# 240 matmuls of the bf16 identity added to TensorE's order in the first two steps of a cross-attention block

## The edit

keep_clock issues n matmuls with the 128x128 bf16 identity as both operands; each starts and stops its own group and writes a PSUM area whose content nobody reads before it is written again. There are seven calls, of 50, 50, 20, 10, 60, 25 and 25 matmuls. The first has the wait for the identities in front, which stood after make_k before. Nothing else is changed.

```diff
+            def keep_clock(out_ap, n):
+
+                for _ in range(n):
+                    mm(out_ap, ident_b[:], ident_b[:], start=True, stop=True, skip_group_check=True)
+
             def first_step(a):
+                pe.wait_ge(idents_ready, 2)
+                keep_clock(scores[:, 0, 0:P], 50)
                 pe.wait_ge(w_split, 1)
                 make_k(a)
-                pe.wait_ge(idents_ready, 2)
+                keep_clock(scores[:, 0, 0:P], 50)
                 turn_z(a)
...
             def second_step(a, b):
 
+                keep_clock(scores[:, 0, 0:P], 20)
                 make_k(a)
+                keep_clock(scores[:, 0, 0:P], 10)
                 turn_z(a)
...
                 first_score(b)
                 make_v(a, 0)
+                keep_clock(bank7[:, 1, 0, :], 60)
                 turn_maxima(b, 0)
                 score(b, 1)
                 make_v(a, 1)
...
                 project(b, 0, a)
                 pe.wait_ge(stacks_set[1], 2)
                 first_score(a)
+                keep_clock(bank4[:, 0, 0:P], 25)
                 project(b, 1, a)
+                keep_clock(bank4[:, 0, 0:P], 25)
                 turn_maxima(a, 0)
                 score(a, 1)
```

## The computation

```python
h = layer_norm(x, ln1_w, ln1_b)
q = h @ q_w + q_b;  k = ctx @ k_w + k_b;  v = ctx @ v_w + v_b     # 16 heads
scores = einsum('bhqd,bhkd->bhqk', q, k) * scale                  # masked
o = softmax(scores) @ v
hidden = o @ cproj_w + cproj_b + x
y = gelu_tanh(layer_norm(hidden, ln2_w, ln2_b) @ fc_w + fc_b) @ proj_w + proj_b
return hidden + y
```

## The kernel as it stood

| | before |
|---|---|
| time, median of 3 runs (lowest, highest) | 260.66 us (259.45, 261.38) |
| the profiled execution: time, span | 260.52 us, 258.7 us |
| mean granted TensorE clock | 0.914 |
| TensorE matmul busy | 229.5 us (89%) |
| VectorE busy | 184.1 us (71%) |
| ScalarE busy | 124.5 us (48%) |
| the chain that ended last, by engine | PE 72%, DVE 15%, issue 6%, DMA 4% |

### One profiled run, no edit

How to read it: one execution, slowest core, us unless ns; L and a number is a source line. 1 busy time by engine, 2 the same in 40 slices (tenths; PEclk the granted TensorE clock), 3 DMA queues, 4 the chain that set the end, 5 groups by cost and what they waited for, 6 DMA issues and landing times.

```text
span 258.7 us, 8205 instructions
## 1 busy us (share of the span) xinstructions
PE 229.5 (89%) x3452; PEld 210.5 (81%) x3452; DVE 184.1 (71%) x379; ACT 124.5 (48%) x269; POOL 92.9 (36%) x104
## 2 busy tenths in 40 slices
PE   0596849967999999899999999999999998799795
PEld 0495838956999899798889899989898997699695
DVE  2998974586369957894689579957994598349661
ACT  3335645223672496149723873387339724442050
POOL 6639532023352156215430644164315311112300
PEclk9959765595799999999999999999999999689999
DMA  6898994003650079309940792089408930100011
GB/s 216 263 291 163 129 178 68 1 5 67 106 117 4 1 184 152 38 4 175 150 47 3 167 169 38 1 167 156 51 3 138 119 34 4 43 0 3 3 41 41
DMA packets 23494, 22.89 MB, mean 88 GB/s; under 512 B 2337, under 2 KB 23201, under 8 KB 23458
## 3 DMA queue, kind: packets, MB, share of 16 engines
q1 hardware_dynamic: 23458, 22.37, 48.2%
HBM read 7.62 MB, written 2.10 MB: 38 GB/s over the span
## 4 chain that ended last, share of the span: by engine, by line
PE 72%; DVE 15%; issue 6%; DMA 4%; ACT 1%; POOL 1%; SPq 0%; ACTq 0%; POOLq 0%; DVEq 0%
PE bank L1026 18%; PE bank L1028 15%; PE bank L1027 15%; PE bank L1101 7%; PE scores L1085 5%; PE scores L1078 4%; PE scores L1056 3%; PE bank L1043 3%; DMA k_stack<-mask_row 2%; DVE recip L821 2%; DVE z L863 1%; DVE g_hi L838 1%; DVE mx L776 1%; PE bank L1164 1%; DMA w_raw_k<-in_k_w 1%
## 5 line engine op out<-in xcount | busy, mean ns | idle before, releaser
L821 DVE RECIPROCAL recip<-bank 128x256 f32<-128x256 f32 x16 | 28.1, 1757 | 22.1 <-PE bank L1101 22.1
L1026 PE MATMUL bank<-z_hi,fc_hi 128*128 128x256 f32 x128 | 38.5, 301 | 0.0
L1026 PE MATMUL bank<-proj_hi,g_hi 128*128 128x256 f32 x128 | 37.3, 291 | 1.0 <-DVE g_lo L840 0.9
L1028 PE MATMUL bank<-z_lo,fc_hi 128*128 128x256 f32 x128 | 36.2, 283 | 0.0
L1027 PE MATMUL bank<-z_hi,fc_lo 128*128 128x256 f32 x128 | 36.2, 283 | 0.0
L1027 PE MATMUL bank<-proj_hi,g_lo 128*128 128x256 f32 x128 | 35.7, 279 | 0.0
L1028 PE MATMUL bank<-proj_lo,g_hi 128*128 128x256 f32 x128 | 35.7, 279 | 0.0
L565 POOL TENSOR_TENSOR o_lo<-o,o_hi 128x256 fp32r<-128x256 f32 x16 | 16.6, 1038 | 40.3 <-ACT o_hi L609 40.3
L616 ACT ACTIVATE fc_raw<-bank,fc_bias 128x256 f32<-128x256 f32 x64 | 26.4, 466 | 5.7 <-PE bank L1028 5.7
L552 POOL TENSOR_TENSOR rs<-ve,power 128x1 f32<-128x1 f32 x16 | 9.0, 566 | 53.7 <-DVE ve L801 53.7
L1026 PEld LDWEIGHTS bank<-z_hi,fc_hi 128*128 128x128 f32 x128 | 24.5, 192 | 1.6
(11 more groups left out here) (114 smaller groups left out, 621.4 us busy)
## 6 DMA issues: line engine op xcount, KB each, us to landing
k_stack<-part_k SPq DMA_DIRECT2D x48, 128.0 KB, 4.4
q_stack<-part_q SPq DMA_DIRECT2D x48, 128.0 KB, 5.5
ctx_in<-in_ctx_t SPq DMA_DIRECT2D x8, 256.0 KB, 5.5
x_in<-in_x SPq DMA_DIRECT2D x8, 256.0 KB, 3.4
out<-y SPq DMA_DIRECT2D x7, 256.0 KB, 2.2
fc_raw<-in_fc_w SPq DMA_DIRECT2D x1, 1024.0 KB, 8.6
proj_raw<-in_proj_w SPq DMA_DIRECT2D x1, 1024.0 KB, 10.9
w_raw_k<-in_k_w SPq DMA_DIRECT2D x1, 256.0 KB, 3.3
```

Source lines behind the costliest of these rows:

```text
L821: ve.reciprocal(recip[:], bank7[:, 1, :, :]).then_inc(recip_made, 1)
L1026: mm(out_ap, a_hi, b_hi, start=first, stop=False, skip_group_check=True)
L1028: return mm(out_ap, a_hi, b_lo, start=False, stop=last, skip_group_check=True)
```

## A guess before measuring

From about 36 to 51 us and 58 to 67 us the chain runs almost only through TensorE, mostly at clock 0.50. Terms: -2.3 - 3 + 0.5 + 0.3 + 1 = -3.5 us, giving 257.0 us, range 253.5 to 261.0.

## Timing with the edit

Change in run time: -1.1%.

| | before | after |
|---|---|---|
| first measurement, median (lowest, highest) | 261.02 us (259.45, 261.79), 4 runs | 257.35 us (256.77, 258.62), 4 runs |
| ratio to before | | 0.9888 (0.9846 to 0.9930) |
| the profiled execution: time, span | 260.52, 258.7 us | 258.62, 256.8 us |
| mean granted clock | 0.914 | 0.947 |
| repeated later, on chip 0, median (lowest, highest) | 260.47 us (258.55, 263.23), 23 runs | 256.47 us (253.04, 259.59), 6 runs |

The change makes the kernel faster: by the ratios 1.1% in the first measurement and 2.3% in the second, by the medians 1.4% and 1.5%.

A forecast was written before the change was run, and what follows sets the result against it.

The forecast's parts named there:

- a high clock behind the filled hole: Dense matmuls where TensorE waits keep the clock high; 36.2 to 51.3 us would shrink by 6 us on TensorE alone.
- The stretch from 36 to 51 us shrinks by 2.3 us: Before the first reciprocal: only about 2.3 us of gain come through, because VectorE finishes proj_lo at 46.6 us.
- The 60 need 4.8 us in a hole of 4.57: TensorE's wait for the maxima: the 60 dummies slightly overrun it, entered in the sum as +0.3 us.
- The first 100 delay the transposes of z by 1 us: Around the first make_k: both groups of 50 delay turn_z by about 1 us, partly swallowed by proj_lo; +0.5 us in sum.
- The last 25 cost 1 to 2 us where no hole is, and the clock gives 3 us after 59.5 us: Next scores' maxima come 2 us later, partly idle anyway, +1 us in sum; the step after 59.53 us gives 3 of 8.5.
- The strongest way to the other side: Clock stays 0.50 in the first 100, turn_z 4 us late, about 263.5 us; slower by over 1% had chance 0.11.

## Looking back

### Why the prediction came close, and where its steps failed

It forecast 257.0 us from 260.7, by a sum of gains at full clock and losses by dummies that overrun their holes; 257.35 us were measured, and 256.47 us in a repetition. The main cause of the gain is the first that the prediction named, a high clock behind the filled hole: **the 60 dummies in the hole ahead of the first turned maxima can keep TensorE's clock at 1.00 behind it, and the stretch from turn_maxima(b, 0) to the first reciprocal then takes 9.07 us instead of 12.73.** With these 60 alone the kernel had a ratio of 0.984 to before (0.980 to 0.987, median 258.64 us against 260.47); with the other 180 and not the 60 it was 0.995 (0.991 to 0.999, median 260.06 us); with the first 130 alone 1.002, with the last 50 alone 0.996, neither apart from 1. By the medians of all executions these gains, 1.8 us and 0.4 us, do not add up to the 4.0 us of all 240 (six executions); no run shows whether that is the scatter or whether the groups help each other. In all four profiles without the 60 the stretch takes 12.73 us; in four of the five with them, or 100 in their place, 9.07 to 9.48.

Step by step:

- **The stretch from 36 to 51 us shrinks by 2.3 us.** The mechanism held, its size and its certainty did not. In the profile of the first measurement the part up to the first reciprocal did not shrink at all (12.72 us), because the clock was 0.50 again from 35 us on. Where the clock held, it gave 3.65 us. The prediction had taken the end of VectorE's proj_lo (46.6 us), the low part of a weight, as fixed. It is not: the chain of waits of the repeated change runs from the turned maxima through ScalarE and GpSimd to it, so a faster TensorE brings it forward as well: it ends 9.2 us after the turned maxima instead of 10.5, and those 1.3 us come on top of the 2.3. So it was in all four profiles in which the clock held (9.2 us), and it was 10.5 us in the five others. That step failed. The chain, from the repetition:

```profile
40.65 0.37 ACT v_bd L642
41.04 0.26 ACT n_t L595
41.30 0.53 ACT ctx_hi L621
41.99 1.26 POOL ctx_lo L460
43.25 0.67 POOL rs L467
43.95 0.74 DVE z L863 x2
44.69 2.20 DVE proj_lo L947
46.88 1.68 DVE recip L821
```

 TensorE is not on this chain from 39.5 us, where ScalarE takes over, to 49.2 us. From turn_maxima at 37.73 us to the end of proj_lo it is 9.2 us (46.89 - 37.73), and it was 10.5 before (46.64 - 36.19). This is also why the clock's fall to 0.59 behind 44 us costs nothing here: the kernel with 100 dummies had 1.00 throughout and took the same 9.08 us. Where the clock fell earlier, at 43 us (the change without its last 25 dummies), the reciprocal waited 0.31 us for TensorE and the stretch took 9.48 us.

- **The 60 need 4.8 us in a hole of 4.57.** At full clock they need 3.52 us, 59 ns each, not the 80 ns that a shift matmul takes, and the hole is not fixed. In the first profile the clock was already 1.00 ahead of it, so make_v ended at 29.2 us instead of 31.6, while VectorE had the maxima ready only 0.75 us earlier; the hole was 6.2 us, 2.69 of it stayed empty, and the clock fell. In the repetition make_q ran at half clock, the same 60 began at 33.78 us, took 3.86 us and ended at 37.6, at the very moment of the maxima, and the clock held. It held too where 1.25 us of the hole stayed empty (the change without its last 25 dummies). The profile of the kernel with 60 alone shows the cost on that side: they began at 35.78 us and the maxima, ready at 38.7 us, waited until 39.23.

- **The first 100 delay the transposes of z by 1 us.** They did not: the transposes began at 12.48 us, and at 12.56 before. The first 50 took 5.51 us, so that make_k began 0.55 us later than before, and the second 50 at full clock took 2.96 us, with 0.63 us of waiting left. The Trainium skill, "TensorE: Matmul & The Clock Gate", section "Wait — 56ns, not 53.3ns?", gives 107 ns cold and 56 ns warm for such matmuls back to back; this trace has 59 ns for the second 50 (2.96 / 50). But heating the first steps is also worth nothing: they run in VectorE's and the DMAs' shadow, and with the first 130 alone the kernel took 261.09 us.

- **The last 25 cost 1 to 2 us where no hole is, and the clock gives 3 us after 59.5 us.** In all five profiles with both groups of 25 the stretch in which they stand, from the first reciprocal to the full step, took 12.0 us, 1.4 more than the 10.61 of before; without the last 25 it was 10.92, so these alone cost 1.07 us, which is the 1 us of the sum. The return, from there to the third reciprocal, was 3.3 us when the clock held (9.97 for 13.30, three profiles), 2.06 in the first profile, where it fell at 62 us, and 0.65 in the profile with 100 in place of the 60. But 13.30 us is not a fixed base: with the first 130 dummies alone, and none in this place, the same stretch took 11.84 us. The prediction also tied this low clock to the 1.92 us wait for the split output; before, the clock still read 1.00 from 56 to 57.5 us, behind that wait, and 0.50 only from 58 us, in the next wait of 1.79 us. The net in times is small: the last 50 alone measured 0.996 of before (0.991 to 1.001).

- **The strongest way to the other side** (the clock stays low in the dummies, 263.5 us) did not happen: the first 50 were cold for the most part (4.57 to 5.51 us in six profiles, 110 ns each in the longest), but the second 50 took 2.96 or 2.97 us in every profile that has them. What can ruin it is a clock that falls elsewhere. With 100 dummies for the 60 the stretch was at full clock in the profile, which took 262.06 us, and one other execution took 263.9 us.

That the predicted time came so near is thus partly luck: an unearned 0.75 us at the start, two costs that were not paid in the profiles of the change (0.5 us for the first 100, 0.3 for the 60) and a gain that comes in some executions and not in others. In the ten executions of the change that were timed in the two measurements, the five with a mean clock of 0.966 or more took 253.0 to 256.8 us, the five with 0.953 or less 257.9 to 259.6. That these are the ones in which the 60 did and did not hold the clock is likely from the two that were profiled (0.973 with 9.07 us, 0.947 with 12.72), but only those two show it.

What stays open: why turn_maxima(b, 0) came at 35.4 us in one profile and at 39.2 in another. Where I followed it, it goes back to the landing of the mask row in the k stack, which ScalarE awaits before it writes part_k (23.78 us in the first profile after, 24.54 before, 26.39 with only the last 50, where no dummy stood in front). It varies from profile to profile by more than the change has to give there. In seven of the nine profiles turn_maxima came 11.65 or 11.66 us behind this write, and 12.57 and 13.00 us where the dummies overran the maxima (100 in place of the 60, the 60 alone). In the four profiles in which the clock held the row was late, 25.97 to 26.23 us, so a part of the 3.65 us is lost ahead of them: the first reciprocal stood at 46.8 to 48.3 us, against 48.2 to 50.8 us in the five others. The late row does not hold the clock by itself, for with only the last 50 it was the latest of all and the stretch took 12.73 us. Whether the 60 hold the clock only where it is late is open.

### What to carry to other kernels

In these runs dummy matmuls paid where the clock fell ahead of a long stretch in which TensorE was the chain: 60 of 240 gave 1.6% by themselves, and 130 where other engines set the pace gave nothing. Ask what limits the stretch next: here the end of proj_lo on VectorE set the 9.07 us. Size them by their measured 59 ns and by the end of the hole, which moves with the clock: a group that heats TensorE ahead of a wait can make that wait longer (4.57 to 6.2 us here). Take the time from many executions, since whether a group holds the clock differs from one to the next, and a single profile can be one in which it did not.

### What the runs showed of the hardware

- A TensorE that is busy without a gap can stay at the low level for long. Before, it worked from 36.2 to 50.8 us at 0.50, with 4.00 us busy in every 4, and rose only then; the work was scores, shifts and weigh matmuls of 64 to 128 columns, column sums of one column, and few wide ones. With dummies in front, the same work ran at 1.00 to its end in one profile (100 dummies), and in three others (60 dummies) to 43, 44.7 and 45.5 us, where the clock fell to 0.50 although TensorE was busy.
- Clock falls come and go in places that the kernels have in common. With 100 dummies for the 60 the clock fell between 182 and 188 us, with only the last 50 between 160 and 166 us, in stretches where the other profiles are at 1.00, each time behind a short wait of TensorE (1.94 and 2.22 us):

```profile
PE scores L1056 <- issue: 2.6, 2, 2.2
```

 This is the waits view of TensorE from 100 to 200 us, with only the last 50: two waits at the scores, the longer 2.2 us. The full step around the longer one took 29.3 us, and 25.5 to 26.3 in the other profiles.
- The fall near 220 to 230 us, at the change to the last MLP, cost about 3 us: the profile without the last 25 has none there, and from its last turn_maxima to its end it takes 38.0 us, where the others take 40.8 to 41.4 (the repeated change, which falls for half as long, 40.0). No dummies stand there in any of these kernels; filling that hole wasn't tried.
- The Trainium skill says in "TensorE: Matmul & The Clock Gate", section "What's actually happening", that the count of matmuls at the low clock differs from run to run of one kernel. The runs here vary in the same way, by the granted clock: the change had a mean clock from 0.940 to 0.973 in ten executions, the kernel before from 0.908 to 0.940 in the 23 of the second measurement.
